# Shared expert units moved between the last pieces of attention, in a vision tower with routed experts

**Profile.** How to read it: one execution, slowest core, us unless ns; L and a number is a source line. 1 busy time by engine, 2 the same in 40 slices (tenths; PEclk the granted TensorE clock), 3 DMA queues, 4 the chain that set the end, 5 groups by cost and what they waited for, 6 DMA issues and landing times.

```text
span 371.5 us, 9355 instructions
## 1 busy us (share of the span) xinstructions
PE 325.2 (88%) x3278; PEld 265.6 (71%) x3278; DVE 244.5 (66%) x552; ACT 160.4 (43%) x359; POOL 160.6 (43%) x232
## 2 busy tenths in 40 slices
PE   3489989999999776689799999999999999999950
PEld 2367878787788575668588887777787777788730
DVE  0128878777877757789998779974654655555540
ACT  1136557765658764333323556633323323333300
POOL 0234456577565226006817124555445345344221
PEclk9789999999999859699999999999999999999995
DMA  7554323433222400645367657333232232332221
GB/s 256 152 190 159 97 86 118 119 117 113 78 82 83 137 24 28 209 164 131 83 116 205 152 147 199 58 58 44 45 58 41 50 58 34 54 52 38 30 28 14
DMA packets 18322, 36.33 MB, mean 98 GB/s; under 512 B 3269, under 2 KB 10920, under 8 KB 18280
## 3 DMA queue, kind: packets, MB, share of 16 engines
q1 hardware_dynamic: 11848, 27.71, 23.4%
q0 software_dynamic: 6432, 8.03, 14.6%
HBM read 28.52 MB, written 7.21 MB: 96 GB/s over the span
## 4 chain that ended last, share of the span: by engine, by line
PE 57%; DVE 16%; POOL 7%; ACT 7%; issue 6%; DMA 3%; SPq 1%; DVEq 0%; ACTq 0%; POOLq 0%
PE bank L654 18%; PE bank L667 12%; PE bank L669 6%; PE bank L525 5%; PE bank L436 3%; POOL weights L887 3%; ACT weights L701 3%; PE bank L474 2%; PE bank L607 2%; DMA weights<-in_out_bias 2%; DVE weights L1096 2%; PE bank L514 2%; DVE weights L994 2%; DVE hid_lo L1090 2%; POOL weights L889 1%
## 5 line engine op out<-in xcount | busy, mean ns | idle before, releaser
L654 PEld LDWEIGHTS bank<-x_t,weights 128*128 x1200 | 84.3, 98 | 26.0
L654 PE MATMUL bank<-x_t,weights 128*128 128x128 f16 x1200 | 99.8, 219 | 0.0
L791 ACT ACTIVATE act_out<-bank 128x512 f32<-128x512 f32 (+2 forms) x72 | 42.3, 588 | 117.4 <-PE bank L654 81.5
L667 PE MATMUL bank<-weights,hid_hi 128*128 x200 | 76.3, 382 | 0.0
L969 POOL DMA_INDIRECT out_rows<-y,add_id x26 | 42.4, 1629 | 73.8 <-DVE y L1261 64.7
L1088 DVE TENSOR_SCALAR hid_hi<-act_out 128x512 f16<-128x512 f32 (+2 forms) x72 | 31.2, 433 | 51.0 <-ACT act_out L791 50.9
L669 PE MATMUL bank<-weights,hid_lo 128*128 x200 | 54.5, 273 | 0.0
L1090 DVE SCALAR_TENSOR_TENSOR hid_lo<-act_out,hid_hi 128x512 f16<-128x512 f32 (+2 forms) x72 | 50.1, 696 | 2.5
L1096 DVE SCALAR_TENSOR_TENSOR weights<-stage,weights 128x1024 f16<-128x1024 f32 x36 | 43.6, 1226 | 4.6 <-ACT weights L755 4.5
L436 PE MATMUL bank<-weights 128*111 128x256 f32 x132 | 35.3, 423 | 8.5 <-DMA weights<-in_w_embed 5.7
L755 ACT ACTIVATE weights<-stage 128x1024 f16<-128x1024 f32 x36 | 37.0, 1046 | 0.0
(11 more groups left out here) (133 smaller groups left out, 518.4 us busy)
## 6 DMA issues: line engine op xcount, KB each, us to landing
stage<-in_w_ffn SPq DMA_DIRECT2D x36, 512.0 KB, 4.5
weights<-in_patches SPq DMA_DIRECT2D x11, 333.0 KB, 3.0
x_rows<-rows SPq DMA_DIRECT2D x11, 111.0 KB
out_rows<-weights SPq DMA_DIRECT2D x10, 111.0 KB
out_rows<-y POOLq DMA_DIRECT2D x9, 119.0 KB, 3.5
weights<-in_w_embed SPq DMA_DIRECT2D x1, 768.0 KB, 4.5
weights<-in_w_qk SPq DMA_DIRECT2D x1, 512.0 KB
slot_rows<-x_rows,gather_id POOLq DMA_INDIRECT x26, 3.6
```

The source lines that it names most:

```text
L654: mm = nc.tensor.matmul(o, weights[:, bass.ds(base + 2 * k * CHUNK + 2 * (col - col % D) + w * D + col % D, P)], x_t[:, b, (2 * x + k) * P ...
L667: nc.tensor.matmul(bank[5 + b][0:m, :], hid_hi[:, b, c * P:c * P + m], weights[:, bass.ds(at, 2 * D)], start=(c == 0), stop=False)
L791: nc.scalar.activation(d_, s_, ACT.Silu, scale=1.0 / (X_SCALE * W_SCALE)).then_inc(hid_acted, 1)
```

**Timings so far.**

| what | value |
| --- | --- |
| time, median of 3 runs | 374.34 us (372.99 to 374.45) |
| profiled execution, its own time / its span | 373.42 us / 371.5 us |
| TensorE matmul busy | 325.2 us (88%) |
| VectorE / ScalarE / GpSimd busy | 244.5 / 160.4 / 160.6 us |
| ScalarE split of a weight chunk (L755) | 36 x 1.046 us |
| VectorE split of a weight chunk (L1096) | 36 x 1.226 us |
| SiLU of a hidden half (L791) | 72 x 0.588 us |
| share of the chain that ended last | PE 57%, DVE 16%, POOL 7%, ACT 7% |

**Reference program.**

```python
h = patches @ W.T + b                          # 32 images, 36 patches of 768, D = 256
h = concat([cls_tok, h], axis=1)               # 37 tokens an image, 1184 in all
# attention per image: 4 heads, causal softmax, mixed with a linear memory read
h = h + attention(layernorm(h))                # g*A_mem + (1-g)*softmax(q k) v, then Wo, bo
x = layernorm(h)
shared = silu(x @ shared_w1.T) @ shared_w2.T   # hidden 1024
gates, idx = top_k(x @ gate_w.T, 2)            # 8 experts, softmax over the two
routed = sum(gate * (silu(x @ w1[e].T) @ w2[e].T) for e in idx)
h = h + shared + routed
```

**Modification.** The attention loop stops after step 11, and the rest of its pieces is written out on each engine with shared units 0 to 3 between them. Shared up products use banks 1 and 5, shared down products bank 2 (6 in turn later) in matmuls of 256 columns, with one accumulator in place of two. ScalarE writes the high hidden halves of shared units. Routing on VectorE is cut into six pieces between the units, and VectorE fills the table's values in place of GpSimd. Thirteen chunks instead of 16 are split within the attention. The down product of slot tile 24 stands in the first half of the last up product. The core of the diff:

```diff
-        STEP_CHUNKS = [0, 1, 2] + [1] * (NT - 2) + [2, 1, 1, 0]
+        STEP_CHUNKS = [0, 1, 2, 1, 1, 2, 1, 2, 1, 2, 0]
-        LATE_SHARED = [0] + [1] * (UNITS - 1)
-        LATE_SLOT = [2, 2, 2, 2, 2, 1, 0]
+        LATE_SHARED = [0, 0, 0, 0, 1, 1, 1, 2, 2, 2]
+        LATE_SLOT = [2, 2, 2, 2, 2, 2, 2]
+        def rows_bank(t):
+            return bank[3] if t < NT - 3 else bank[0]
+        def up_bank(n, half_):
+            return 1 + 4 * half_ if n < UNITS else 2 * (n % 2) + half_
+        def down_bank(n):
+            if n >= UNITS:
+                return 5 + n % 2
+            return 6 if n >= 5 and n % 2 else 2
...
+            def shared_up(n, half_):
+                m = tokens_of(n)
+                if n == 0:
+                    wait_split(pe, CHUNKS)
+                    if half_ == 0:
+                        pe.wait_ge(xln_t_ready, NT)
+                    else:
+                        pe.wait_ge(qk_copied, NT)
+                else:
+                    pe.wait_ge(hid_acted, 2 * (n - 1) + half_ + 1)
+                pe.wait_ge(x2_t_ready, last_tile(n) + 1)
+                up_half(n, half_, m, 0, lambda q: x2_t[:, q, n * UNIT:n * UNIT + m])
+            def shared_down(n, half_):
+                m = tokens_of(n)
+                pe.wait_ge(lo_ready, 2 * n + half_ + 1)
...
+                for c in range(4 * half_, 4 * half_ + 4):
+                    at = 2 * KC * CHUNK + c * 2 * D
+                    for hid, w in ((hid_hi, 0), (hid_hi, 1), (hid_lo, 0)):
+                        mm = nc.tensor.matmul(bank[down_bank(n)][0:m, 0:D], hid[:, n % 2, c * P:c * P + m],
+                                              weights[:, at + w * D:at + (w + 1) * D],
...
-            for s in range(STEPS):
+            for s in range(NT + 1):
...
-            for n in range(1, UNITS):
-                shared_up(n)
-                if n == 1:
+            turn_prob(NT - 2)
+            turn_attn(NT - 3)
+            scores(NT - 1)
+            project_out(NT - 3)
+            shared_up(0, 0)
+            shared_up(0, 1)
+            turn_prob(NT - 1)
+            mix_values(NT - 2)
+            turn_rows(NT - 4)
+            shared_up(1, 0)
+            logits(NT - 4)
+            shared_up(1, 1)
+            turn_attn(NT - 2)
+            mix_values(NT - 1)
+            project_out(NT - 2)
+            shared_down(0, 0)
+            turn_attn(NT - 1)
+            shared_down(0, 1)
+            project_out(NT - 1)
+            turn_rows(NT - 3)
+            shared_up(2, 0)
+            logits(NT - 3)
+            shared_up(2, 1)
+            turn_rows(NT - 2)
+            shared_down(1, 0)
+            shared_down(1, 1)
+            turn_rows(NT - 1)
+            logits(NT - 2)
+            shared_up(3, 0)
+            logits(NT - 1)
+            shared_up(3, 1)
+            for n in range(4, UNITS):
+                shared_down(n - 2, 0)
+                shared_down(n - 2, 1)
+                if n == 8:
+                    inverse()
+                shared_up(n, 0)
+                if n == 4:
+                    ranks()
+                shared_up(n, 1)
...
+            def last_slot(j):
+                this_expert, last_expert = base_of[j], base_of[j - 1]
+                n, b = UNITS + j, j % 2
+                pe.wait_ge(x_t_ready, j + 1)
+                for c in range(HC):
+                    up_chunk(n, b, P, this_expert, c)
+                    if c < HC // 2:
+                        down_chunk(n - 1, 1 - b, P, last_expert, 2 * c)
+                        down_chunk(n - 1, 1 - b, P, last_expert, 2 * c + 1)
...
+            def shared_hi(n, half_):
+                m = tokens_of(n)
+                act.wait_ge(hid_acted, 2 * n + half_ + 1)
+                if n >= 2 and half_ == 0:
+                    act.wait_ge(y_ready, n - 1)
+                src = act_out[:, half_].rearrange("p (a b) -> p a b", b=P)[:, :, 0:m]
+                dst = hid_hi[:, n % 2, half_ * 512:half_ * 512 + 512].rearrange("p (a b) -> p a b", b=P)[:, :, 0:m]
+                nc.scalar.mul(dst, src, H_SCALE).then_inc(hi_ready, 1)
...
-                nc.vector.tensor_scalar(four(hid_hi), src, H_SCALE, None, ALU.mult).then_inc(hi_ready, 1)
+                if n >= UNITS:
+                    nc.vector.tensor_scalar(four(hid_hi), src, H_SCALE, None, ALU.mult).then_inc(hi_ready, 1)
...
+            top2(NT - 1)
+            find_members()
+            shared_lo(3, 0)
+            shared_lo(3, 1)
+            shared_y(2)
+            find_tiles()
+            shared_lo(4, 0)
+            find_places()
+            shared_lo(4, 1)
+            shared_y(3)
+            find_experts()
+            fill_tiles()
+            shared_lo(5, 0)
+            shared_lo(5, 1)
+            fill_values()
+            shared_y(4)
+            late_lo(4)
+            shared_lo(6, 0)
+            shared_lo(6, 1)
+            fill_rows(0)
+            shared_y(5)
+            fill_rows(1)
+            late_lo(5)
+            shared_lo(7, 0)
+            shared_lo(7, 1)
+            shared_y(6)
+            late_lo(6)
+            slot_tables()
```

More of the change, by code:

```diff
@@ L119, in build @@
         keep = part(2 * HEADS)
+        PATCH_CHUNK = EARLY * CHUNKS + used[0] // CHUNK
         s_patch = part(2, PC, T)
@@ L167, in build @@
         top_f = sb("top_f", [P, 2, NT])
-        temp = y[:].rearrange("p a b -> p (a b)")
+        temp = s_patch.rearrange("p a b c -> p (a b c)")
         rank = temp[:, 0:96].rearrange("p (a b) -> p a b", b=8)
@@ L267, in build @@
         NCHUNK = (EXPERTS + 1) * CHUNKS
-        FRONT_CHUNKS = EARLY * CHUNKS
         STEPS = NT + 5
-        STEP_CHUNKS = [0, 1, 2] + [1] * (NT - 2) + [2, 1, 1, 0]
-        assert sum(STEP_CHUNKS) == FRONT_CHUNKS and len(STEP_CHUNKS) == STEPS
+        STEP_CHUNKS = [0, 1, 2, 1, 1, 2, 1, 2, 1, 2, 0]
+        STEP_CHUNKS += [0] * (STEPS - len(STEP_CHUNKS))
+        FRONT_CHUNKS = sum(STEP_CHUNKS)
+        assert FRONT_CHUNKS <= EARLY * CHUNKS
         def chunks_at(step):
@@ L315, in build, with tokens_of, last_tile @@
         block = ctx.enter_context(nc.Block())
-        S0 = NT
+        def rows_bank(t):
[6 more added lines that the diff above has]
+            return 6 if n >= 5 and n % 2 else 2
+        def tokens_of(n):
+            return min(UNIT, TOKENS - n * UNIT)
+        def last_tile(n):
+            return (n * UNIT + tokens_of(n) - 1) // T
         @block.sync
@@ L409, in turn_attn @@
                 if t >= 2:
-                    pe.wait_ge(x2_t_ready, t - 1)
+                    pe.wait_ge(x2_t_ready, min(t - 1, NT - 3))
                 for k in range(KC):
@@ L441, in turn_rows @@
                 pe.wait_ge(row_lo_ready, t + 1)
-                pe.wait_ge(attn_t_ready, min(t + 2, NT))
+                if t < NT - 3:
+                    pe.wait_ge(attn_t_ready, t + 2)
+                else:
+                    pe.wait_ge(attn_ready, NT)
                 if t >= 1:
@@ L529, in up_half @@
                 mm.then_inc(hid_ready, 1)
-            def shared_up(n):
+            def shared_up(n, half_):
                 m = tokens_of(n)
[L534 to L537, removed]
-            for s in range(STEPS):
-                if 0 <= s - 3 < NT:
+                if n == 0:
[4 more added lines that the diff above has]
+                        pe.wait_ge(qk_copied, NT)
+                else:
+                    pe.wait_ge(hid_acted, 2 * (n - 1) + half_ + 1)
[4 more added lines that the diff above has]
+                pe.wait_ge(lo_ready, 2 * n + half_ + 1)
+                if half_ == 0:
+                    if n == 0:
+                        pe.wait_ge(prob_t_ready, NT)
+                    elif n < 5:
+                        pe.wait_ge(y_scaled, n)
+                    elif n == 5:
+                        pe.wait_ge(top_done, NT)
+                        pe.wait_ge(v_copied, NT)
+                    else:
+                        pe.wait_ge(y_scaled, n - 1)
+                for c in range(4 * half_, 4 * half_ + 4):
[3 more added lines that the diff above has]
+                                              weights[:, at + w * D:at + (w + 1) * D],
+                                              start=(c == 0 and hid is hid_hi and w == 0),
+                                              stop=(c == HC - 1 and hid is hid_lo))
+                if half_:
+                    mm.then_inc(y_ready, 1)
+            for s in range(NT + 1):
+                if 0 <= s - 3:
                     turn_prob(s - 3)
-                if 0 <= s - 1 < NT:
+                if 0 <= s - 1:
                     turn_xln(s - 1)
@@ L545, in _ @@
                     embed(s)
-                if 0 <= s - 4 < NT:
+                if 0 <= s - 4:
                     turn_attn(s - 4)
-                if 0 <= s - 2 < NT:
+                if 0 <= s - 2:
                     scores(s - 2)
-                if 0 <= s - 1 < NT:
+                if 0 <= s - 1:
                     project(s - 1)
-                if s == NT + 1:
```

(197 more changed lines are left out.)

55 lines of the change are left out of this document (9 added, 46 removed).

**After the run.** New time over old: 0.9725, so faster.

The changed kernel takes 363.46 us (median of four runs, 362.11 to 364.15) against 373.66 us for the kernel before in the same runs: a ratio of 0.9725, 95% interval 0.9681 to 0.977. The profiled execution took 362.11 us with a span of 360.0 us.

What follows compares the result with a forecast made beforehand. It took TensorE or VectorE as nearly always full from 153 us, the attention's tail ahead running almost alone. 374.3 less 12.5 (earlier slot tile 0), plus 4 (wait), less 1.3 (end) gave 364.5 us, range 358.5 to 369.5.

Steps and rivals of the forecast that it cites:

- The mechanism that it named: Ahead of the first slot tile: units 0 to 3 fill the attention's tail and VectorE is relieved; slot tile 0 12.5 us earlier.
- the attention's tail was filled: In the 33.3 us to 153.3, TensorE busy only 22.6 us at clock 0.75: units 0 to 3 fill it.
- the prediction's danger: In-order queues delay the last images' attention chain some 10 us; slot tile 0 again at 208, 377 us; slower: chance 0.07.
- VectorE's relief: Behind the tail: high halves to ScalarE 9.0 us, output reads about 4 us off VectorE, table values some 3 us back.
- The missed step: Ahead of the first slot tile: 6 to 7 us of waits, moving its start from about 189 unhindered to near 196.
- The two figures, 30 and 26: From last router result to the inverse: VectorE about 30 us of work, TensorE 26.
- The wait at slot tile 7: Slot tile 7 needs all 36 chunks, the last two split behind tile 5's output: a wait of about 4 us.
- The end: At slot tile 24: sums finish half a step sooner, scatter starts after 357.67 and takes 3.78 us; about 1.3 us gained.

**Why the prediction was right in its sum and wrong in three of its terms.**

It forecast 364.5 us (358.5 to 369.5); 363.46 was measured. The mechanism that it named holds, but that the sum came so near is luck: slot tile 0 came 17.6 us earlier and not 12.5, the slot tiles lost 6.6 us and not 4, and the end gained 0.6 and not 1.3. The misses of 5.1, 2.6 and 0.7 us, the first one way and the others the other way, nearly cancelled.

**Main cause: the attention's tail was filled, as forecast.** In the 27 us before 153.3 us the old kernel had TensorE busy for 18.6 us at a mean clock of 0.70; the changed one has it busy 25.3 of 27.9 us at 1.00, and the attention still ends at the same time. With the changed kernel's pieces in one other order, all attention first and the units behind, the kernel took 378.2 us instead of 363.5, and the tail again had clock 0.71 and 9.5 us of idle time. So the interleaving is worth 14.7 us, more than the whole measured gain of 10.2. The Trainium skill says, in Perfetto Trace Analysis, section Optimization Strategy, that where a kernel has several regimes bound by different engines, interleaving them may improve the time; this case agrees, with 14.7 us.

Counted from one instruction ahead of the tail that all three run, slot tile 0 starts after 83.5 us in the old kernel, after 77.6 with the units behind the attention, and after 63.1 in the changed one. So of the 17.6 us by which it came earlier the order of the pieces gave 14.5 and the change's other parts together 5.8, and 2.8 were lost before that instruction.

Where the order's 14.5 us come from can be added up from the two traces, within 0.2. Ahead of the last router product the changed kernel runs 168 up and 48 down matmuls of shared units, 14.1 us at full clock (2.54 us for 48 and 2.62 for 24). Another 2.0 us is clock: with the units behind the attention, their first 96 matmuls took 7.09 us instead of 5.08. Against that the attention's own chain became 1.8 us longer, since its pieces now queue behind shared work; the prediction's danger, that this queueing costs some 10 us, came to so much.

**A loss put at nothing: the attention loop.** The prediction has no term for the loop ahead of the tail, which became 2.8 us longer. The three last steps in which the changed kernel splits two chunks take 12.9, 12.0 and 12.0 us; the kernel before, with one chunk in each, took 10.8. In the four variants that were run these steps take 12.0 to 13.6 us. The doubled splits were not changed by themselves, so that they are the cause is not shown.

**VectorE's relief: worth 3.1 us, and only the high halves were tried.** The prediction counted some 10 us of work taken off VectorE as part of the way to an earlier first slot tile. With the high halves (the high f16 parts of the shared units' hidden values) alone put back on VectorE the kernel took 366.6 us, 3.1 more. In the run with the units behind the attention, TensorE was busy for all of the 53.8 us from the last router product to slot tile 0, where before the change it was idle for 4.1 of 55.9. No wait for VectorE was left there, but the matmuls themselves filled the time, and the stretch became only 2.1 us shorter.

**The missed step: 6 to 7 us of waits ahead of the first slot tile.** The prediction set VectorE's work from the last router result to the inverse (the matmuls that turn the routing tables into slots) at 30 us and TensorE's at 26, and so put slot tile 0 at 196 us. In the trace the last router result is read at 153.96 and the last table is done at 178.96: 25.0 us, gaps included. TensorE reaches the inverse at 179.02 and has waited 0.3 us at most since; from 126 us on it idled 2.65 us in all, and slot tile 0 starts at 190.92. The two engines meet within 0.1 us.

The two figures, 30 and 26, account for 4 of the 6 to 7 us; the prediction does not derive the rest. TensorE's figure was about right (25.1 us), VectorE's 5 us too high, and the rows show why. Before the change VectorE's stretch lasts 32.9 us (153.37 to 186.27). Take off 4.5 for the high halves and 1.7 for the second output reads and add 2.9 for the table values, and an estimate of 29.6 us is left, close to the prediction's 30, which seems to have left all else in place. VectorE's groups in that stretch (busy us, mean ns, idle before), before and after:

```profile
L1090 DVE SCALAR_TENSOR_TENSOR hid_lo<-act_out,hid_hi 128x476 f16<-128x476 f32 x9 | 6.9, 771 | 0.3
L1096 DVE SCALAR_TENSOR_TENSOR weights<-stage,weights 128x1024 f16<-128x1024 f32 x4 | 5.2, 1305 | 0.0
```

```profile
L1214 DVE SCALAR_TENSOR_TENSOR hid_lo<-act_out,hid_hi 128x476 f16<-128x476 f32 x8 | 5.0, 654 | 0.1
L1220 DVE SCALAR_TENSOR_TENSOR weights<-stage,weights 128x1024 f16<-128x1024 f32 x1 | 1.2, 1222 | 0.0
```

The change's own list leaves one chunk split ahead of the inverse where there were four: 4.0 us. The low halves give 1.9 us more, partly because there is one fewer and partly because three of the nine had taken 1.00 us, beside GpSimd's filling of the table, and the others 0.66. VectorE's waits for TensorE, 2.0 us in place of 0.7, take 1.3 us back. The kernel before, VectorE's timeline:

```profile
174.06 1.00 DVE L1090 SCALAR_TENSOR_TENSOR hid_lo<-act_out,hid_hi 128x476 f16<-128x476 f32 x1
...
183.30 0.66 DVE L1090 SCALAR_TENSOR_TENSOR hid_lo<-act_out,hid_hi 128x476 f16<-128x476 f32 x1
```

and GpSimd's, where the fill runs from 172.66 to 182.43:

```profile
172.66 1.89 POOL L942 TENSOR_TENSOR weights<-weights,s_tid 111x286 f16<-111x286 f16 x1 [0.88 <-DVE weights L1222]
...
177.99 4.44 POOL L942 TENSOR_TENSOR weights<-weights,gate_parts 111x286 f16<-111x286 f16 x3
```

The changed kernel fills the values on VectorE, in 2.9 us for all of them. The Trainium skill states, in SBUF — State Buffer, section Who interferes with whom, that a VectorE instruction with two SBUF inputs contends with a GpSimd instruction that reads SBUF; the 1.00 against 0.66 us agree. No run here put the fill back on GpSimd by itself, so what its move is worth is not measured.

**The wait at slot tile 7: foreseen, mis-sized.** The place was right: the last two chunks are split behind tile 5's output. The term of 4 us was too small: TensorE waited 4.8 us, and the first three pairs of pieces behind it ran at half clock, 1.75 us more, which the prediction did not count. It took TensorE as full from there to 355 us, for which the rows that it cites, ending at 208.5 us, are no source; the trace bears it out, with 135.0 us busy of the 135 from 214 to 349 before the change. With those two splits moved into slot tiles 4 and 5 the kernel took 358.7 us, 4.75 less; so that is what the placement cost against a better one. With them moved into shared units 5 and 6 nothing was gained (362.6 us): the slot tables then came 2.6 us later and the gathered rows were waited for. A further 0.9 us was lost in slot tile 0, whose up product took 3.76 us instead of 2.86; the prediction had no term for it.

**The end: 1.3 us forecast, 0.6 measured.** Counted from the last up piece of tile 24, that tile's sums finish 2.7 us earlier than before, but its scatter now waits for tile 23's to land. The last three scatters follow one another, 4.35 and 4.63 us apart, so the chain hangs on the output of tile 23, whose scatter starts 3.35 us behind that piece in both kernels.

**What to carry to other kernels.**

A dependent chain that runs alone on an engine leaves its idle time and, here, half of the clock; independent work cut into pieces of a microsecond or two and queued between the chain's links gains both. The chain pays a little for it: here 1.8 us, for 14.1 us of work done in its gaps. Each time work is moved for such a gain, follow what stands behind it in every queue: here two 1.2 us splits at the end of their list cost 4.8 us of wait and another 1.75 at a lower clock, and the first place tried for them gave nothing back. A forecast of a stretch counts its operations anew, by the lists of the changed kernel: three splits that had left the stretch were most of the 5 us by which VectorE's work was overrated. To compare two executions, count from an instruction that both have: by the times from the start alone, the 2.8 us lost ahead of the tail do not show.

**What was not expected of the hardware.**

- TensorE's clock did not return at once: after 4.8 us without matmuls at slot tile 7 the next three pairs of pieces, 3.7 us, ran at half clock (granted 0.54).
- The first slot tile's up product, 48 matmuls, took 3.76 us in the changed kernel and 2.86 before, at full clock in both; the DMA share while it ran was 1.01 and 0.13. In three of the experiments it took 3.76 to 3.79 us as well, with shares of 0.98 to 0.99. In the one with two chunks in units 5 and 6 it took about 3.1 us, with a share of 0.49 and a clock of 0.88. Whether the transfers are the cause was not tried.
- Splitting a 512-column matmul into two of 256 cost nothing: a unit's down product takes 2.62 us in the changed kernel and about 2.60 before (5.14 per unit less 2.54 for the up product).
